# Moving the shared-expert work of three of sixteen dispatch groups from the dispatch to the start of the attention stage

### Which function is being tuned?

```python
def _L0_ffn_ref(hidden_states, rms_w, gate_w, w13, w2, sw_gate, sw_up, sw_down):
    ...
    x = _rmsnorm(hidden_states, rms_w).reshape(-1, Hh)
    logits = x.astype(jnp.float32) @ gate_w.astype(jnp.float32).T
    probs = jax.nn.softmax(logits, axis=-1)
    topk_w, topk_ids = jax.lax.top_k(probs, K)
    ...
    shared = jax.nn.silu(x @ sw_gate) * (x @ sw_up) @ sw_down
    out = (moe_out + shared).reshape(B, S, Hh) + residual
    return out
...
x = L0_attn_x
x = x + 0.5 * _L0_ffn_ref(_layernorm(x), ...)
x = x + _L0_attn_ref(_layernorm(x), ...)
x = x + 0.5 * _L0_ffn_ref(_layernorm(x), ...)
```

### What does the change do?

For the last three groups (13, 14, 15) the dispatch leaves out `gate_up`, the SiLU, the product, `down` and the addition; their base rows are stored without the shared expert. Since the two buffers of `gate_up` are then free, groups 14 and 15 are turned in them. Near the experts' end, after the store of expert 58 of 0 to 63, the three groups' normalised rows (3 x 512 KB) and the shared expert's three weights (3 x 128 KB) are loaded into a room that is free then; TensorE turns one group before the last expert's `down` and two after it, and ACT and DVE copy them out. At the start of the attention's block TensorE works the shared expert of the three groups instead of the 30 products of zeros, ACT and DVE do their parts of it, GpSimd adds the results to the base rows after the first sums, and they are stored again between the fills of zeros. ACT and DVE wait for these stores at position 15 of the first iteration, since the buffers lie over others that are used from there.

In the dispatch:

```diff
+
...
+        def turned_in(g):
+
+            return (ps_gate, ps_up) if g > WORKED else ps_t
...
-                sp.wait_ge(half_added, g + 1)
-                sp.wait_ge(base_ready, g + 1)
+                if g < WORKED:
+                    sp.wait_ge(half_added, g + 1)
+                    sp.wait_ge(base_ready, g + 1)
+                else:
+                    sp.wait_ge(based, GT * (g + 1))
...
-                silu_of(g)
+                if g < WORKED:
+                    silu_of(g)
...
-                if g == GROUPS - 1:
-                    add_shared(g - 1)
+                if g < WORKED:
+                    shared_hidden(g)
                 places(g)
-                if 0 < g < GROUPS - 1:
+                if 0 < g <= WORKED:
                     add_shared(g - 1)
...
-            add_shared(GROUPS - 1)
...
-                if g:
+                if g > WORKED:
+                    pe.wait_ge(hidden_ready, WORKED)
+                    pe.wait_ge(xn_t_ready, g)
+                elif g:
 
                     pe.wait_ge(index_done, GT * g)
...
-                        last = pe.transpose(ps_t[k][:, t * P:(t + 1) * P], xn[g % RN][:, t, k * P:(k + 1) * P], consts["eye"][:, :])
+                        last = pe.transpose(turned_in(g)[k][:, t * P:(t + 1) * P], xn[g % RN][:, t, k * P:(k + 1) * P], consts["eye"][:, :])
...
+                if g > WORKED:
+                    pe.wait_ge(index_done, GT * g)
...
-                gate_up(g)
+                if g < WORKED:
+                    gate_up(g)
...
+                if 0 < g <= WORKED:
...
-            down(GROUPS - 1)
...
```

In the experts, on SP, ACT, DVE and PE:

```diff
+            def load_late():
+                sp.wait_ge(home.split, 6)
+                for n in range(late.N):
+                    sp.dma_start(late.rows[n], rows(xn_d, late.group(n))).then_inc(late_loaded, 16)
+                sp.dma_start(late.sw_gate, w["sw_gate"].rearrange("(k p) n -> p k n", p=P)).then_inc(late_loaded, 16)
+                sp.dma_start(late.sw_up, w["sw_up"].rearrange("(k p) n -> p k n", p=P)).then_inc(late_loaded, 16)
+                sp.dma_start(late.sw_down, w["sw_down"]).then_inc(late_loaded, 16)
...
+                if e == EXPERTS - 6:
+                    load_late()
...
+            act.wait_ge(late_turned, 2)
+            for k in range(KD):
+                act.activation(late.rows_t[1][:, k, :], late_banks[1][k], ACT.Copy).then_inc(late.turned_ready, 1)
...
+            for n in (0, 2):
+                dve.wait_ge(late_turned, n + 1)
+                for k in range(KD):
+                    bank = late_banks[n][k]
+                    dve.tensor_copy(late.rows_t[n][:, k, :], bank[:, :]).then_inc(late.turned_ready, 1)
...
+            def turn_late(n):
+                pe.wait_ge(late_loaded, 16 * (late.N + 3))
+                for k in range(KD):
+                    for t in range(GT):
+                        last = pe.transpose(late_banks[n][k][:, t * P:(t + 1) * P], late.rows[n][:, t, k * P:(k + 1) * P], consts["eye"][:, :])
+                last.then_inc(late_turned, 1)
...
+                if e == EXPERTS - 1:
+                    turn_late(0)
                 down(e)
+            pe.wait_ge(x_split, EXPERTS)
+            turn_late(1)
+            turn_late(2)
...
```

In the attention's block, on SP, POOL, ACT, DVE and PE:

```diff
+            for n in range(late_groups.N):
+                sp.dma_start(late_base[n], rows(base_d, late_groups.group(n))).then_inc(late_loaded, 16)
...
+                if n == 3:
+                    for held in range(late_groups.N):
+                        sp.wait_ge(late_added, LOADED + held + 1)
+                        sp.dma_start(rows(base_d, late_groups.group(held)), late_base[held]).then_inc(late_stored, 16)
...
+            pool.wait_ge(late_loaded, LOADED + 16 * late_groups.N)
+            for n in range(late_groups.N):
+                pool.wait_ge(late_copied, LOADED + 2 * (n + 1))
+                pool.tensor_tensor(late_base[n], late_base[n], late_shared[n], ALU.add).then_inc(late_added, 1)
...
-            act.activation(table_in[:, :], consts["partition"][:, :], ACT.Gelu)
+            def late_silu(n):
+                act.wait_ge(late_products, LOADED + 2 * n + 1)
+                act.activation(late_hidden[n], late_gate[n][:, :], ACT.Silu).then_inc(late_silu_ready, 1)
+
+            def copy_late(n):
+                act.wait_ge(late_down_ready, LOADED + n + 1)
+                for k in range(2):
+                    act.activation(late_shared[n][:, 2 * k:2 * k + 2, :], late_down[n][k], ACT.Copy, scale=0.5).then_inc(late_copied, 1)
...
                     if j == 0 and pos == 15:
+                        act.wait_ge(late_stored, LOADED + 16 * late_groups.N)
...
+            late_silu(0)
+            late_silu(1)
+            copy_late(0)
+            late_silu(2)
+            act.activation(table_in[:, :], consts["partition"][:, :], ACT.Gelu)
+            copy_late(1)
             turned_hi(0, TURN_M, n_t, n_hi)
+            copy_late(2)
...
                     if j == 0 and pos == 15:
+                        dve.wait_ge(late_stored, LOADED + 16 * late_groups.N)
...
+            def late_hidden_of(n):
+                dve.wait_ge(late_silu_ready, SPLIT + n + 1)
+                dve.wait_ge(late_products, LOADED + 2 * n + 2)
+                dve.tensor_tensor(late_hidden[n], late_hidden[n], late_up[n][:, :], ALU.mult).then_inc(late_hidden_ready, 1)
+
+            late_hidden_of(0)
             dve.wait_ge(base_loaded[0], 16)
...
+                if t == 1:
+                    late_hidden_of(1)
...
+            late_hidden_of(2)
...
-            pe.wait_ge(added, 6)
-            keep_turning(pe, acc[2][:, 0:D], consts["zeros"], 30)
+            def late_gate_up(n):
+                pe.wait_ge(late_groups.turned_ready, 2 * late_groups.N)
+                if n == 2:
+                    pe.wait_ge(late_hidden_ready, SPLIT + 1)
+                for wt, dst in ((late_groups.sw_gate, late_gate[n]), (late_groups.sw_up, late_up[n])):
+                    for k in range(KD):
+                        last = pe.matmul(dst[:, :], wt[:, k, :], late_groups.rows_t[n][:, k, :], start=(k == 0), stop=(k == KD - 1))
+                    last.then_inc(late_products, 1)
+
+            def late_down_of(n):
+                pe.wait_ge(late_hidden_ready, SPLIT + n + 1)
+                for t in range(GT):
+                    last = pe.matmul(late_down[n][t // 2][:, t % 2, :], late_hidden[n][:, t * P:(t + 1) * P], late_groups.sw_down, start=True, stop=True)
+                last.then_inc(late_down_ready, 1)
+
+            late_gate_up(0)
+            late_gate_up(1)
+            late_down_of(0)
+            late_gate_up(2)
+            late_down_of(1)
+            late_down_of(2)
+            pe.wait_ge(late_copied, LOADED + 2 * 2)
             pe.wait_ge(n_ready, 8)
             turn(n_of(0), None, 0)
+            pe.wait_ge(late_copied, LOADED + 2 * late_groups.N)
             for j in range(HALVES):
                 iteration(j)
...
```

More of the change, by code:

```diff
@@ L167, in load_weights, with __init__, part, group @@
             sp.dma_start(self.w2[e][:, :], self.w["w2"][e, :, :]).then_inc(self.weights_loaded, 16)
+class Late:
+    N = 3
+    def __init__(self, kit, home):
+        room = home.room[:, :, :].rearrange("p n a -> p (n a)")
+        size = GT * D
+        def part(first):
+            return room[:, first:first + size]
+        self.rows = [part(7168 + n * size).rearrange("p (t d) -> p t d", t=GT) for n in range(self.N)]
+        self.rows_t = [part(2048 + n * size).rearrange("p (k n) -> p k n", k=KD) for n in range(self.N)]
+        at, wide = 2048 + self.N * size, KD * INNER
+        self.sw_gate, self.sw_up = [room[:, at + n * wide:at + (n + 1) * wide].rearrange("p (k n) -> p k n", k=KD) for n in range(2)]
+        self.sw_down = room[:, at + 2 * wide:at + 2 * wide + D]
+        self.turned_ready = kit.sem("late_turned_ready", gathers=True)
+    def group(self, n):
+        return GROUPS - self.N + n
 def dispatch(nc, outer, tag, consts, routing, x, w, xn_d, base_d, home, early):
     RX, RN, RB, F = 6, 4, 5, 2
+    WORKED = GROUPS - Late.N
     with ExitStack() as ctx:
@@ L365, in copy_turned @@
                 act.wait_ge(turned, g + 1)
-                if g >= F:
+                if g - F >= WORKED:
+                    act.wait_ge(logits_ready, g - F + 1)
+                elif g >= F:
                     act.wait_ge(gate_ready_up, g - F + 1)
                 for k in range(KD):
-                    last = act.activation(xn_t[g % F][:, k, :], ps_t[k][:, :], ACT.Copy)
+                    last = act.activation(xn_t[g % F][:, k, :], turned_in(g)[k][:, :], ACT.Copy)
                 last.then_inc(xn_t_ready, 1)
@@ L493, in _ @@
                     places_at(g - 1)
-                shared_hidden(g)
-                if g == GROUPS - 1:
-                    add_shared(g - 1)
+                if g < WORKED:
+                    shared_hidden(g)
                 places(g)
-                if 0 < g < GROUPS - 1:
+                if 0 < g <= WORKED:
```

(29 more changed lines are left out.)

### Where does the old version spend its time?

How to read it: one execution, slowest core, us unless ns; L and a number is a source line. 1 busy time by engine, 2 the same in 40 slices (tenths; PEclk the granted TensorE clock), 3 DMA queues, 4 the chain that set the end, 5 groups by cost and what they waited for, 6 DMA issues and landing times.

```text
span 2068.8 us, 32648 instructions
## 1 busy us (share of the span) xinstructions
PE 1942.4 (94%) x11058; PEld 1656.1 (80%) x11058; DVE 1317.0 (64%) x3545; ACT 1085.0 (52%) x1990; POOL 975.6 (47%) x1152
## 2 busy tenths in 40 slices
PE   6996999699999999999999999999999998788887
PEld 4775898578888888888888888888888877788865
DVE  5995666555566566575576665765756655555559
ACT  6873676444445455454454554554544545555665
POOL 5664667453254444444534544444444123466642
PEclk9998999899999999999999999999999999899999
DMA  8543999692032031120220310111100220888859
GB/s 275 188 148 128 288 303 297 214 321 79 1 102 82 21 103 49 54 90 24 92 82 22 102 41 21 62 31 32 46 21 26 72 70 30 260 294 296 318 208 327
DMA packets 231960, 269.99 MB, mean 131 GB/s; under 512 B 21297, under 2 KB 181874, under 8 KB 231794
## 3 DMA queue, kind: packets, MB, share of 16 engines
q1 hardware_dynamic: 207218, 200.66, 29.9%
q0 software_dynamic: 24576, 67.24, 9.8%
HBM read 150.29 MB, written 117.54 MB: 129 GB/s over the span
## 4 chain that ended last, share of the span: by engine, by line
PE 71%; DVE 3%; issue 3%; POOL 1%; ACT 1%; another core or an unknown queue 1%; DMA 0%; ACTq 0%; DVEq 0%; POOLq 0%; SPq 0%
PE attention_ring L2155 25%; PE attention_acc L2185 17%; PE attention_acc L2175 8%; PE attention_work L2256 2%; PE attention_work L2279 2%; PE attention_acc L2451 2%; PE attention_work L2276 2%; PE attention_work L2232 2%; PE attention_ring L2439 2%; PE attention_ring L2366 2%; PE attention_work L2205 1%; PE attention_work L2143 1%; PE attention_acc L2439 1%; PE attention_ring L2426 1%
## 5 line engine op out<-in xcount | busy, mean ns | idle before, releaser
L1829 DVE TENSOR_TENSOR attention_hid<-attention_gelu,attention_hid 128x512 fp32r<-128x512 f32 x384 | 283.0, 737 | 463.5 <-ACT attention_gelu L1454 261.3
L1451 ACT ACTIVATE attention_hid<-attention_ring,home_b 128x512 fp32r<-128x512 f32 x384 | 264.2, 688 | 513.1 <-PE attention_ring L2155 490.5
L2185 PE MATMUL attention_acc<-attention_hid,home_w_h 128*128 128x512 f32 x1024 | 360.6, 391 | 1.3 <-DVE home_room L1846 1.3
L1454 ACT ACTIVATE attention_gelu<-attention_ring,home_b 128x512 f32<-128x512 f32 x384 | 261.7, 682 | 0.0
L2185 PEld LDWEIGHTS attention_acc<-attention_hid,home_w_h 128*128 128x128 f32 x1024 | 192.2, 188 | 46.9 <-DVE home_room L1846 6.9
L2155 PE MATMUL attention_ring<-attention_n_t_h,home_w_h 128*128 128x512 f32 x512 | 203.9, 398 | 1.6 <-DVE attention_n_t_l L1821 1.6
L2175 PE MATMUL attention_acc<-home_w_h,attention_hid 128*128 128x256 f32 x1024 | 204.0, 282 | 0.0
L2155 PE MATMUL attention_ring<-attention_n_t_h,home_w_l 128*128 128x512 f32 x512 | 199.9, 391 | 0.0
L2155 PE MATMUL attention_ring<-attention_n_t_l,home_w_h 128*128 128x512 f32 x512 | 199.8, 390 | 0.0
L2185 PE MATMUL attention_acc<-attention_hid,home_w_l 128*128 128x512 f32 x512 | 199.3, 389 | 0.0
L1287 POOL DMA_INDIRECT home_room<-expert_rows,routing_slots x128 | 137.5, 1074 | 84.4 <-issue 34.3
(11 more groups left out here) (341 smaller groups left out, 4740.8 us busy)
## 6 DMA issues: line engine op xcount, KB each, us to landing
slot_rows<-const_zeros SPq DMA_DIRECT2D x16, 1088.0 KB
early_w<-in_L_ffn_w SPq DMA_DIRECT2D x64, 256.0 KB, 4.3
expert_rows<-experts_y SPq DMA_DIRECT2D x64, 256.0 KB
token_rows<-const_zeros SPq DMA_DIRECT2D x16, 1024.0 KB
home_room<-in_L_ffn_w SPq DMA_DIRECT2D x64, 256.0 KB
final_y_rows<-token_rows SPq DMA_DIRECT2D x32, 512.0 KB, 7.7
final_y_rows<-slot_rows SPq DMA_DIRECT2D x40, 272.0 KB
dispatch_x_in<-in_L_attn_x SPq DMA_DIRECT2D x16, 512.0 KB, 6.6
```

What stands on the lines that cost most here:

```text
L1451: act.activation(hid[n % PARTS][0][:, :], ring[n % RING][:, :], ACT.Gelu, bias=b1[:, m, c:c + 1])
L1454: act.activation(gelu[n % GELUS][:, :], ring[n % RING][:, :], ACT.Gelu, bias=b1[:, m, c:c + 1]).then_inc(ring_free, 1)
L1829: dve.tensor_tensor(hid[n % PARTS][1][:, :], gelu[n % GELUS][:, :], hid[n % PARTS][0][:, :].bitcast(fp32), ALU.subtract).then_inc(hid_read ...
L2185: last = pe.matmul(acc[e % 3][:, :], w2[m][wp][:, c, k * P:(k + 1) * P], hid[s][xp][:, :], start=(c == 0 and q == 0), stop=(c == FC - 1 an ...
```

### How fast was the old version?

| what | value |
|---|---|
| time, median of 3 runs | 2069.83 us (2067.23 to 2073.63) |
| profiled execution: own time, span | 2070.58 us, 2068.8 us |
| mean granted TensorE clock, share of full | 0.982 |
| busy share of the span: PE, DVE, ACT, POOL | 94%, 64%, 52%, 47% |
| dispatch, last product of the lists begins | 173.29 us |
| experts, last product ends / last copy of results begins | 390.5 us / 390.53 us |
| attention, first instructions on ACT / first gather on POOL | 393.66 us / 394.48 us |
| attention, first turning of rows on PE / first ring product | 411.08 us / 413.74 us |
| dispatch, group 14, DVE from the maxima to the mask of both choices | 154.00 to 156.77 us |
| dispatch, group 14, first counting rows on POOL | 156.92 us, 1.29 us |

### What did the forecast say?

TensorE was taken to set the dispatch's pace, with a latency chain left once work is removed. 10 us gained there, less 3 at the experts' end and 2 at the attention's start, gave 5 us faster: 2065 us, 8 in 10 between 2058 and 2071.

### Did it help?

Change in run time: +0.28%.

The changed kernel takes 2077.21 us (median of 27 runs, 2071.37 to 2085.97) against 2071.32 us for the kernel before (27 runs, 2066.16 to 2075.53): ratio 1.0028, 95% interval 1.0019 to 1.0037. It is 5.9 us slower; 5 us faster was forecast.

A forecast was written before the change was run, and what follows sets the result against it.

The forecast's parts named there:

- 5 us lost at the border of the experts and the attention: Experts' end and attention's start: 3 us and 2 us of the dispatch's gain come back as cost.
- Minus 10 us in the dispatch, all of it on the path: Dispatch, groups 13 to 15: leaving out gate_up and down saves 10 us, all on the path, since experts await the lists.
- 6.2 us a group from the latency chain: Dispatch: router 1.8 us, choice on VectorE 2.8, counts on GpSimd 1.3, then places, remain near 6.2 us in all.
- 3, 3 and 4: Dispatch: groups 13 and 14 save about 3 us each, group 15 with its tail about 4.
- About 3 us at the experts' end, the wait for the rows included: Experts' end: turnings, a copy out and the wait for 1.9 MB of late loads cost 3 us.
- About 2 us at the attention's start, since the clock stands at 0.50: Attention's start: 15.7 us of products at full clock fit in 17.4, but at clock 0.50 stick out by about 2.
- The additions on GpSimd fit before position 15: Attention's first iteration: GpSimd's additions and the second stores should fit before position 15; no cost in the sum.
- The strongest way to the other side: Experts' end and attention's start: rows some 3 us late, clock drops, groups run at half speed; costs 13 us, gives 2073.

### Why was the prediction wrong?

The forecast was 10 us gained in the dispatch, 5 us lost at the border of the experts and the attention. The main cause of the loss is that the dispatch gave back nearly nothing: with the dispatch part alone the kernel took 0.9999 of the time before (0.9981 to 1.0018), by its interval a gain of at most 4 us. The second cause is that the border cost more: with the border part alone the kernel took 1.0045 (1.0030 to 1.0060), 9.3 us and not 5.

**"Minus 10 us in the dispatch, all of it on the path": this step failed.** From the router of group 13, where the change begins, to the last product of the lists the kernel took 31.2 us before and 31.7 us changed, where 21.2 were forecast. With TensorE's holes filled by products of zeros it took 26.7 us. So of the missing 10.4 us the lower clock took 5.0, and the other 5.4 are a chain that was longer than the prediction counted. The clock's share varies: in the trace of the dispatch part alone the stretch took 29.3 us, since there the lower level in group 13 lasted 3.4 us and not 6.8. Three things were left out.

- The clock. I took every duration from rows in which TensorE was never idle, and used them for a TensorE that waits. With its holes it stood at the lower level for 6.8 us of group 13 and from 158 us on; the router of group 15 took 3.65 us instead of 1.98, the down of group 12 3.62 instead of 1.89. Filling the holes kept the clock at 1.00 and brought these back to 1.98 and 1.89 us. With the dispatch part alone and filled the kernel took 0.9975 of the time before (0.9964 to 0.9985; another series than that of the 0.9999).
- The feeder. The row of group 14's turning shows a wait of 2.05 us for GpSimd's weighing, which ended at 145.09 us. Before, 3.5 us of gate_up stood ahead of the turning and covered it. The removed work had been hiding the wait for the next rows, which came 9.2 us after those of group 13 (weighing from 133.51 and from 142.73 us), the old pace.
- VectorE's order. I counted 6.2 us a group from the latency chain. Even with the clock at 1.00 groups 13 and 14 took 8.5 and 7.4 us (142.21 to 150.66 to 158.04), and group 15 with its tail 10.8: 0.8, 1.6 and 2.2 us less than before, 4.6 in all, where 3, 3 and 4 were forecast. VectorE takes its work in program order: group 13's router began at 142.21 us, but VectorE turned to its maxima at 146.13 us, behind the product of group 12 and the addition of group 11, and in group 14 it still adds the shared expert of group 12 first.

**"About 3 us at the experts' end, the wait for the rows included": near in size, with another wait.** From the down of expert 60 to the first instruction of the attention the changed trace loses 2.5 us (385.55 to 398.03 against 383.67 to 393.66). About 1.7 us of it is a wait of the down of expert 62, and 0.7 the one turning ahead of the last down; the two turnings behind it cost nothing to speak of (4.4 us from there to the attention against 4.3). The late rows were there in time; what came late was, by the order of the queue, expert 62's second weights (w2), asked for behind them. The size is not firm: from the down of expert 60 to that of 63 the four traces with the loads at this place lose 2.4, 2.8, 4.6 and 5.9 us against before. Asked for eight experts earlier, the same loads made expert 54 wait 5.08 us, and the kernel took 1.0065 of the time before in its series.

**"About 2 us at the attention's start, since the clock stands at 0.50": mechanism wrong, cost 0.9 us.** TensorE had been turning rows until just before and the clock was 1.00. The first turning of the attention came 18.4 us after the stage's first instruction against 17.4. Shortly ahead of it TensorE had waited 2.22 us for VectorE's product of the third late group, which stands in VectorE's order behind the sums of the gathered rows.

**"The additions on GpSimd fit before position 15": a term put at nothing, and it was 3.6 us.** They did fit, but beside them four operations of VectorE took 5.75 instead of 1.66 us, TensorE waited 1.92 us and then ran at the lower clock for 3.4 us. With additions of four elements the growth of the shift against before, from 5.3 to 8.9 us, was gone; the kernel was 2.2 us faster, which the noise does not separate. The Trainium skill, "SBUF — State Buffer", sections "Who interferes with whom" and "Summary: rules for kernel authors", says that an instruction of VectorE with two inputs in SBUF and one of GpSimd that reads it hold each other up, the second waiting for the whole of the first. The trace agrees: the longest of the four took 2.62 us against a median of 0.47, about one late addition (2.2 to 2.7 us). That the four read two inputs each from SBUF is in the kernel's text (the gathered rows and the base rows).

The strongest way to the other side was named as late rows and a clock lost at the border, 13 us of cost instead of 5 and 2073 us. The clock was lost, but in the dispatch, and the time lies 4 us beyond it.

What stays open: how much of an earlier start the experts' stage keeps. From its first product to the down of expert 57 it took 192.4 and 193.1 us in the two traces with the old dispatch, and 194.7 to 197.6 us in the five with the new one and the late loads where they were or absent. The lower clock does not tell them apart: it stood for 18.5 and 27.3 us of this stretch in the two, for 18.4 to 24.2 in the five. TensorE's waits of over 0.3 us do so only in part: 17.9 and 14.7 us in the two, 17.6 to 20.6 in the five. Whether this is chance or goes with the earlier start was not tried. With one trace of each kernel, one of the five from another chip, it can't be told; the medians say that the filled dispatch part alone, whose lists end 5 us earlier, is worth 5 us in all (3 to 7.5 by the interval).

### What carries over to other kernels?

Work taken out of a full TensorE is worth its duration only if TensorE stays full: list what else feeds it at the old pace, and price what is left at the lower clock too, or plan a filling. Ask for moved loads where the transfers have room; that they should also stand behind those that the next products need is argued here and was not tried. An addition on a free engine isn't free if it holds up a busy one, as GpSimd's held up VectorE's here; check what that engine does at that moment.

### What did the runs show of the hardware?

Short waits of an otherwise full TensorE could halve its clock: with one of 2.05 us in group 13 it went to the lower level for 6.8 us, with one of 1.92 us in the attention for 3.4 us. Not each such wait did so: around one of 2.10 us at 302.4 us, in the experts of the changed kernel, the clock stayed at 1.00, and with one of 2.03 us at the same turning of group 14 in the kernel with the dispatch part alone the lower level lasted 3.4 us. Products of zeros, in all about 8.4 us of TensorE's time in 27 us of dispatch, held it at 1.00; waits of 0.5 to 1.3 us were left between them.

Four additions of 128x256 on VectorE took 5.74 to 5.75 us in three traces beside GpSimd's additions of 128x1024, and 1.67 us where these were of four elements.
